# A shared preparation with 128-column units and later waits, together with a projection whose third tile runs in four column groups

## What was changed

In the preparation the values start two and the exponential one step later, fewer idle matmuls run between the values, the products of the first two orders write both 64-column halves (128 columns), the skew matrices are made one group a step (`skew(c)`) with the copy on ACT beside it, the load of the modulation weights goes from ACT's queue to SyncE's, and the store of the values is one DMA for each half. The first two inputs are loaded during the preparation, the last `basis` products move to later places, and eight matmuls that nobody reads stand in the slot ahead of the first. In the projection the third tile is computed in four column groups, each of 32 features and a quarter of the tokens, so DVE handles 64 columns of it; x1k is put in that layout by four small copies, the store is two DMAs, and the MLP's load puts the four copies together again.

```diff
-VALUES, EXPM, MODULATION, SETUP = (4, 10), 20, (46, 53), 12
+VALUES, EXPM, MODULATION, SETUP = (6, 12), 21, (46, 53), 8
@@ on_sync of prepare
-                for g in range(4):
-                    c = slice((4 * hf + g) * 512, (4 * hf + g + 1) * 512)
-                    sp.dma_start(dram["A"][:, c], vall[32 * g:32 * g + 32, hf]).then_inc(v_out, 16)
-                sp.wait_ge(v_out, 64 * hf + 64)
+                sp.dma_start(dram["A"][:, 2048 * hf:2048 * hf + 2048].rearrange("b (g n) -> g b n", g=4), vall[:, hf]).then_inc(v_out, 16)
+                sp.wait_ge(v_out, 16 * hf + 16)
...
+                if k == RAW - 1:
+                    sp.dma_start(adaw, io["adaT"].rearrange("r k (m n) -> r k m n", m=6)).then_inc(ada_in, 16)
+            for p in range(2):
+                sp.dma_start(keep["xs"][:, p], io["x"][p]).then_inc(keep["x_in"][p], 16)
@@ on_scalar of prepare
-                if s == EXPM - 2:
+                if 0 <= s - EXPM + 1 < CH:
+                    c = s - EXPM + 1
                     act.wait_ge(masks, 2)
-                    for c in range(CH):
-                        act.wait_ge(ac_sb, c + 1)
-                        nc.scalar.activation(BD[lo, CH * c:CH * c + CH, lo], Ac[lo, CH * c:CH * c + CH], ACT.Copy).then_inc(bd_act, 1)
-                    act.dma_start(adaw, io["adaT"].rearrange("r k (m n) -> r k m n", m=6)).then_inc(ada_in, 16)
+                    act.wait_ge(ac_sb, c + 1)
+                    nc.scalar.activation(BD[lo, CH * c:CH * c + CH, lo], Ac[lo, CH * c:CH * c + CH], ACT.Copy).then_inc(bd_act, 1)
@@ on_vector of prepare
-            def skew():
+            def skew(c):
                 dve.wait_ge(a_in, 64)
                 dve.wait_ge(masks, 2)
-                for c in range(CH):
-                    q = slice(CH * c, CH * c + CH)
-                    nc.vector.tensor_tensor(Ac[:, q], Ald[:, q], mask[:, None, :].broadcast_to([128, CH, D]), ALU.mult).then_inc(ac_sb, 1)
+                q = slice(CH * c, CH * c + CH)
+                nc.vector.tensor_tensor(Ac[:, q], Ald[:, q], mask[:, None, :].broadcast_to([128, CH, D]), ALU.mult).then_inc(ac_sb, 1)
...
-                if s == EXPM - 3:
-                    skew()
+                if 0 <= s - EXPM + 2 < CH:
+                    skew(s - EXPM + 2)
@@ on_tensor of prepare
-                    if k == 0:
-                        mm = nc.tensor.matmul(o[:, 0:D], BD[:, q], Ac[:, q], start=True, stop=True)
-                    elif k == 1:
-                        mm = nc.tensor.matmul(o[:, D:2 * D], BD[:, q], Ac[:, q], start=True, stop=True)
+                    if k < 2:
+                        mm = nc.tensor.matmul(o.rearrange("p (e n) -> p e n", e=2), BD[:, q], Ac[:, q:q + 1].broadcast_to([128, 2, D]),
+                                              start=True, stop=True)
...
-                elif not VALUES[0] <= s < VALUES[1] + KT:
+                elif VALUES[0] <= s < VALUES[1]:
+                    busy(2)
+                elif not VALUES[1] <= s < VALUES[1] + KT:
                     busy()
@@ on_sync of attention
-                sp.dma_start(xs[p][:], io["x"][s].rearrange("o r k t -> (o r) k t")).then_inc(x_in[p], 16)
+                if not fixed(m, 0) and not fixed(m, 1):
+                    sp.dma_start(xs[p], io["x"][s].rearrange("o r k t -> (o r) k t")).then_inc(x_in[p], 16)
...
-                sp.dma_start(x1k[p][:], x1[p][:]).then_inc(keep_in[p], 16)
+                sp.dma_start(x1k[p][:, 0:2], x1[p][:, 0:2]).then_inc(keep_in[p], 16)
+                for q in range(4):
+                    r = slice(REST * q, REST * q + REST)
+                    sp.dma_start(x1k[p][r, 2, 0:TQ], x1[p][r, 2, TQ * q:TQ * q + TQ]).then_inc(keep_in[p], 16)
...
-                sp.dma_start(dram["x2"][s].rearrange("o r k t -> (o r) k t"), x2s[p][:]).then_inc(x2_out[p], 16)
+                sp.dma_start(dram["x2"][s].rearrange("o r k t -> (o r) k t"), x2s[p][:, 0:2]).then_inc(x2_out[p], 16)
+                sp.dma_start(dram["x2r"][s].rearrange("o r (q t) -> o q r t", q=4), x2s[p][:, 2, 0:TQ]).then_inc(x2_out[p], 16)
@@ on_vector of attention
-                nc.vector.scalar_tensor_tensor(x2s[q][:, k], rb[f"pj{k}"][:, 0:T], vector(keep["gate"], m, 2 * GT, k), x1k[q][:, k],
+                t = T if k < 2 else TQ
+                nc.vector.scalar_tensor_tensor(x2s[q][:, k, 0:t], rb[f"pj{k}"][:, 0:t], vector(keep["gate"], m, 2 * GT, k), x1k[q][:, k, 0:t],
                                                ALU.mult, ALU.add).then_inc(x2_sb, 1)
@@ on_tensor of attention
-                    mm = nc.tensor.matmul(o[:, 0:T], w[:, g, c], x[:, g], start=(n == 0), stop=(n == 11))
+                    if k < 2:
+                        mm = nc.tensor.matmul(o[:, 0:T], w[:, g, c], x[:, g], start=(n == 0), stop=(n == 11))
+                    else:
+                        for q in range(4):
+                            mm = nc.tensor.matmul(o[REST * q:REST * q + REST, 0:TQ], w[:, g, 2 * R:2 * R + REST], x[:, g, TQ * q:TQ * q + TQ],
+                                                  start=(n == 0), stop=(n == 11), skip_group_check=True)
...
+                if fixed(centre, -2):
+                    for _ in range(8):
+                        nc.tensor.matmul(OP[:, 0:128], keep["ones"][:], keep["ones"][:], start=True, stop=True)
                 qkv(batch(2), 0, 0, centre)
+                if fixed(centre, -2):
+                    for q in range(12, 16):
+                        basis(q)
@@ load_pair
-    sp.dma_start(xp[:], dram["x2"][bass.ds(number(m) * 2, 2)].rearrange("b r k t -> r k b t")).then_inc(landed, 16)
+    sp.dma_start(xp[:, 0:2], dram["x2"][bass.ds(number(m) * 2, 2)].rearrange("b r k t -> r k b t")).then_inc(landed, 16)
+    for q in range(4):
+        sp.dma_start(xp[REST * q:REST * (q + 1), 2], dram["x2r"][bass.ds(number(m) * 2, 2)].rearrange("b r t -> r b t")).then_inc(landed, 16)
```

More of the change, by code:

```diff
@@ L645, in modulation_turned, with busy @@
                 mm.then_inc(mod_tr, 1)
-            def busy():
-                for _ in range(4):
+            def busy(n=4):
+                for _ in range(n):
                     nc.tensor.matmul(EP[3][:, 0:128], ident[:], ident[:], start=True, stop=True)
@@ L787, in sem @@
             return sems.enter_context(nc.semaphore(name))
-        TH = T // 2
-        xs = [sb(f"xs{p}", [R, KT, T]) for p in range(2)]
+        TH, TQ = T // 2, T // 4
+        xs = [keep["xs"][:, p] for p in range(2)]
         Gb = [sb(f"Gb{p}", [128, W]) for p in range(2)]
@@ L827, in attention @@
         rb = {u: RB[k % 3] for k, (u, _) in enumerate(ORDER)}
-        x_in = [sem("x_in0"), sem("x_in1")]
+        x_in = keep["x_in"]
         keep_in = [sem("keep_in0"), sem("keep_in1")]
@@ L908, in store @@
                 sp.wait_ge(x2_sb, at(m, 3, 3))
-                sp.dma_start(dram["x2"][s].rearrange("o r k t -> (o r) k t"), x2s[p][:]).then_inc(x2_out[p], 16)
+                sp.dma_start(dram["x2"][s].rearrange("o r k t -> (o r) k t"), x2s[p][:, 0:2]).then_inc(x2_out[p], 16)
+                sp.dma_start(dram["x2r"][s].rearrange("o r (q t) -> o q r t", q=4), x2s[p][:, 2, 0:TQ]).then_inc(x2_out[p], 16)
             for p in range(2):
-                sp.sem_inc(x2_out[p], 16)
+                sp.sem_inc(x2_out[p], 32)
             def body(batch, centre):
@@ L916, in body @@
                     for p in range(2):
-                        sp.wait_ge(x2_out[p], 32)
+                        sp.wait_ge(x2_out[p], 64)
                     load_pair(sp, dram, (None, 0), keep["xp"], keep["xf"], pair_in)
                 load(batch(3))
+                if fixed(centre, 0):
+                    sp.dma_start(keep["b1"][:], io["b1"]).then_inc(keep["b1_in"], 16)
                 take_sums(batch(-1))
@@ L928, in on_sync @@
             sp.wait_ge(ready, 2)
-            sp.dma_start(keep["b1"][:], io["b1"]).then_inc(keep["b1_in"], 16)
             slots(sp, B, 3, 2, body)
@@ L1062, in body @@
                 squares(batch(1), 1)
-                if fixed(centre, -1):
-                    basis(12)
-                    basis(14)
                 exponential(batch(-1), 3)
@@ L1092, in body @@
                 high(batch(1), 2)
+                if fixed(centre, -1):
+                    basis(8)
+                    basis(10)
                 high_halves(batch(0), 1)
@@ L1095, in body @@
                 head_squares(batch(1), 0)
+                if fixed(centre, -1):
+                    basis(12)
+                    basis(14)
                 exponential(batch(0), 1)
                 squares(batch(2), 0)
-                if fixed(centre, -2):
-                    basis(8)
-                    basis(10)
                 if fixed(centre, B):
@@ L1121, in add_x @@
                 if th == 0:
-                    wait(dve, keep_in[p], uses(m, 16, 0))
+                    wait(dve, keep_in[p], uses(m, 80, 0))
                 dve.wait_ge(d_mm, at(m, 2, th + 1))
@@ L1283, in x2_tile @@
                 if k == 0:
```

(40 more changed lines are left out.)

## What the kernel has to compute

```python
def _rotation(cond, W, b):
    v = silu(cond) @ W.T + b
    A = zeros((32, 64, 64)).at[:, iu, ju].set(v).at[:, ju, iu].set(-v)
    return expm(A)
U, _ = jnp.linalg.qr(P)                       # P: 288 x 64
R = _rotation(cond, W, b)
z = einsum('btn,nd->btd', x, U)
x = x + einsum('btd,nd->btn', einsum('btd,bde->bte', z, R) - z, U)

mod = silu(c) @ ada_w.T + ada_b               # six vectors of 288; the two gates pass tanh
h = modulate(rmsnorm(x), scale_msa, shift_msa)
q, k, v = split(h @ qkv_w.T + qkv_b)          # q and k normalised per head
o = softmax(q k^T / sqrt(18)) v
x = x + gate_msa * (o @ proj_w.T + proj_b)
h2 = modulate(rmsnorm(x), scale_mlp, shift_mlp)
x = x + gate_mlp * (gelu(h2 @ fc1_w.T + fc1_b) @ fc2_w.T + fc2_b)
```

## Where the time went without the edit

| what | value |
|---|---|
| time, median of 3 | 1346.42 us (1345.1 to 1347.82) |
| the profiled execution, its own time | 1343.43 us |
| span of its trace | 1341.7 us |
| PE busy | 1263.1 us (94%) |
| DVE busy | 1031.7 us (77%) |
| ACT busy | 886.6 us (66%) |
| POOL busy | 304.3 us (23%) |

### Its profile

One profiled execution on the slowest core, in us unless ns is written; L12 is line 12 of the kernel. 1 busy time (PEld: TensorE's weight loads), 2 busy tenths in 40 slices (PEclk: granted clock), 3 DMA queues, 4 the chain that ended last, 5 costly groups with the idle time before them and its releaser, 6 DMA issues.

```text
span 1341.7 us, 33549 instructions
## 1 busy us (share of the span) xinstructions
PE 1263.1 (94%) x11823; PEld 722.7 (54%) x11823; DVE 1031.7 (77%) x2358; ACT 886.6 (66%) x1760; POOL 304.3 (23%) x342
## 2 busy tenths in 40 slices
PE   7999858999999999999999999899999999999997
PEld 4788624555555555555555555444444444444443
DVE  4578657989999899998999999677666676666763
ACT  3468336877878778787787877755655656555562
POOL 3268311111122111122111221101212112121121
PEclk7679978999999999999999999999999999999999
DMA  8522112232232322323232221221121111211111
GB/s 179 132 69 61 38 46 65 61 115 84 91 102 72 115 82 91 98 75 115 72 101 92 81 98 48 100 66 45 44 86 46 44 43 43 74 55 43 43 44 36
DMA packets 71154, 100.45 MB, mean 75 GB/s; under 512 B 20272, under 2 KB 49104, under 8 KB 70992
## 3 DMA queue, kind: packets, MB, share of 16 engines
q1 hardware_dynamic: 70976, 97.57, 23.2%
q10 hardware_dynamic: 112, 1.99, 0.6%
HBM read 57.06 MB, written 23.07 MB: 60 GB/s over the span
## 4 chain that ended last, share of the span: by engine, by line
PE 82%; DVE 7%; issue 3%; DMA 3%; ACT 2%; SPq 1%; POOL 0%; ACTq 0%; DVEq 0%; POOLq 0%
PE scores L1826 16%; PE ring L1417 10%; PE ring L1470 9%; PE heads_out L1458 8%; PE scores L1839 7%; PE heads_out L1839 7%; PE ring L1430 5%; PE scores L1446 5%; PE scores L613 3%; PE ring L1852 2%; PE ring L1399 2%; PE ring L1387 2%; DMA space<-WT_in 1%; DVE x2s L1287 1%; PE ring L1863 1%
## 5 line engine op out<-in xcount | busy, mean ns | idle before, releaser
L968 ACT ACTIVATE pt<-scores 128x1024 f32<-128x1024 f32 x256 | 264.0, 1033 | 144.7 <-PE scores L1446 143.3
L1643 ACT ACTIVATE g<-scores,b1s 128x512 f32<-128x512 f32 x144 | 98.4, 686 | 124.2 <-PE scores L1826 123.7
L1417 PE MATMUL ring<-wh,hha 128*128 128x432 f16 x384 | 136.5, 356 | 33.7 <-DVE hha L1171 32.4
L1756 DVE CAST gh<-g 128x512 f16<-128x512 f32 x144 | 70.3, 488 | 115.3 <-ACT g L1643 114.9
L1826 PE MATMUL scores<-hh,wh 128*128 128x512 f16 x432 | 151.6, 381 | 2.7 <-DVE hh L1746 2.1
L1458 PE MATMUL heads_out<-pt,va 128*32 128x256 f32 x2048 | 137.0, 385 | 2.4 <-ACT OT L977 2.4
L1758 DVE TENSOR_TENSOR pt<-g,gh 128x512 f16<-128x512 f32 x144 | 115.9, 805 | 4.9
L1826 PE MATMUL scores<-hh,wl 128*128 128x512 f16 x288 | 109.8, 381 | 0.0
L1826 PE MATMUL scores<-hl,wh 128*128 128x512 f16 x288 | 109.8, 381 | 0.0
L1470 PE MATMUL ring<-oh,wh 128*128 128x256 f16 x384 | 105.6, 275 | 1.7 <-DVE ol L1277 1.6
L1470 PE MATMUL ring<-ol,wh 128*128 128x256 f16 x384 | 104.7, 273 | 0.0
(11 more groups left out here) (270 smaller groups left out, 3146.4 us busy)
## 6 DMA issues: line engine op xcount, KB each, us to landing
recs<-recs_d SPq DMA_DIRECT2D x128, 128.0 KB, 2.6
xs<-x_in SPq DMA_DIRECT2D x32, 384.0 KB, 3.2
x1k<-x SPq DMA_DIRECT2D x32, 384.0 KB, 2.9
x_d<-x2s SPq DMA_DIRECT2D x32, 384.0 KB, 2.4
y_out<-ys SPq DMA_DIRECT2D x32, 256.0 KB, 2.8
Gb<-G SPq DMA_DIRECT2D x64, 96.0 KB, 3.0
xp<-x_d SPq DMA_DIRECT2D x8, 768.0 KB, 4.8
pt<-x_d SPq DMA_DIRECT2D x8, 768.0 KB, 4.6
```

Of the source, the lines that this page charges most:

```text
L968: nc.scalar.activation(pt[hp % 4][:].rearrange("p e k t -> p (e k t)"), SP[hp % 2][:].rearrange("p e n -> p (e n)"), ACT.Exp).then_inc(p_s ...
L1417: mm = nc.tensor.matmul(o[:, 0:432], x[p][:, k, 128 * t:128 * t + 128], w[:, k, c], start=(n == 0), stop=(n == 6))
L1643: nc.scalar.activation(g[j % 3][:], H1[j % 3][:], ACT.Gelu_apprx_tanh, bias=b1[:, j:j + 1], scale=1.0 / WS).then_inc(g_sb, 1)
L1756: nc.vector.tensor_copy(gh[:, j], g[j % 3][:]).then_inc(gh_sb, 1)
```

## Measured

New time over old: 1.0343, so slower.

The changed kernel takes 1391.15 us (median of 4 runs, 1386.88 to 1399.16) against 1345.76 us of the kernel before in the same session: ratio 1.0343, 95% interval 1.03 to 1.0386. It is slower by 45 us. The forecast direction was right, but the time lies above the range.

What follows compares the result with a forecast made beforehand. The prediction took the step chain to bound the preparation and the reciprocals' loop the attention's slots: 1346 - 18 (preparation) + 31 (about 1 us over 31 slots) = 1359 us. It gave 1358 us, range 1322 to 1384.

Steps and rivals of the forecast that it cites:

- The loop through the reciprocals: Attention: DVE's normalisation waits on this loop without slack to speak of, held three times for 1.7 us in all.
- The size of the push: Attention, SyncE's queue: five more DMA issues push the write of the reciprocals back by about 2.2 us.
- What takes the push up again: Attention: smaller transfers and idle time on DVE take up perhaps 1.1 us, leaving about 1 us a slot.
- PE's shorter third tile becomes a longer wait: Attention's projection: perhaps 0.8 us a slot shorter on PE, which already waits for DVE 26 times in 27 slots.
- The 0.2 us a slot that DVE was to save: Attention's projection: DVE itself saves about 0.2 us on the 64-column tile.
- The preparation gains 18 us: Preparation's step chain: 20 us off, less one unit at the end that comes a step later, 18 us.
- ten steps saved from the lower clock: Preparation, PE's matmuls after the pause: about ten slow steps each gain up to 1.1 us.
- the pause around the skew matrices: Preparation: a stop of some 5 us shrinks by about 4 us, by spreading skew work and moving ACT's DMA.
- the earlier loads and the moved products: Preparation: earlier input load and moved basis products, counted within the 20 us off without a figure of their own.
- The rival in the prediction: Attention: the queue overlaps its issues, reciprocals arrive in time, 0.2 us a slot gained, 1322 us; chance of faster 0.34.

Runs made afterwards that it cites:

- the preparation's part alone: Changed kernel with the projection's part taken back (one copy x1k, one store, third tile over all 128 rows and 256 columns): 1336.66 us, ratio 0.9945 to the kernel before.

## Afterwards

### Why the prediction was right in direction and wrong in size

The main cause of the loss is four small DMA issues ahead of a transfer that the slot depends on. They copy the third tile of the rotated input into its new layout, and stand in SyncE's queue between the store of a finished sequence and the write of the softmax reciprocals. Each takes 0.59 us of that queue, 0.63 us with the gap to the next, so the write starts 2.5 us later for them, and a loop that had hardly any slack becomes the limit of every slot: store, reciprocals to DRAM, spread back, DVE's normalisation, what ACT and DVE do behind it in their fixed order, next store. Two runs show it from both sides: with these copies made by GpSimd the changed kernel took 1339.72 us in place of 1391.15, and the kernel before took 1391.89 us in place of 1346.23 with nothing but four unused copies of that size added at that place. In the traces the attention, which the whole change made 58.3 us longer, was 49.8 us shorter without the four issues, and 45.5 us longer with the four unused ones. The copies were taken out and put in, not moved: that they would cost nothing behind the reciprocals is not shown.

Point by point:

- **The loop through the reciprocals sets the slot: right.** The prediction read it from a wait at DVE's normalisation that was small in the sum (1.7 us over 27 slots), and said that the chain of before runs through it. That chain does so in two slots from 288 to 320 us, but not in those from 560 to 602 us, where it is PE's work; the loop was a close second. A wait of nearly nothing at a consumer does not say that its producer is far from critical. Here the data came just in time: in one slot of before the last of the four spreads is issued at 589.4 us and a spread lands 2.8 us after its issue (median), so at about 592.2 us by this estimate, and the normalisation begins at 592.32 us without waiting. In the changed kernel the same wait is 46.0 us.
- **The size of the push: wrong, this is the step that failed first.** The push is the time by which the write of the reciprocals starts later. The prediction put five more issues at 0.43 us each, the price of the four issues that spread the reciprocals, 2.2 us in all. From the start of the store to the start of the reciprocals' write it was 1.06 us (584.54 to 585.60 us in the trace before) and became 4.46 us (586.21 to 590.67 us): 3.4 us more. The four copies take 2.6 us until the write starts, and the second store, issued in 0.67 us, the other 0.8 us with its gaps. An issue is not priced by its bytes: 8 KB copies took 0.59 us of the queue, the 256 KB copy beside them 0.52 us.
- **What takes the push up again: a little too low.** The prediction took 1.1 us off for smaller transfers and DVE's idle time, and it was 1.5 us: 3.4 us became 1.9 us a slot. Of this 0.9 us is the reciprocals' write, which landed sooner (1.6 us from issue to the spread's start, 2.5 us before); what takes up the other 0.6 us was not measured piece by piece. So the attention lost 58.3 us and not 31.
- **PE's shorter third tile becomes a longer wait: right.** The prediction put the saving on PE at 0.8 us a slot. The third tile's matmuls took 0.49 us for the last sequence, in place of 1.31 us (36 matmuls of the three tiles in 3.93 us before), and PE's wait for DVE at the next `qkv` rose from 16.0 to 46.7 us. With the copies on GpSimd this wait was still 43.0 us and a slot took 21.0 us, as before. The 0.2 us a slot that DVE was to save did not show in the time either: that run took 1339.72 us, and the kernel with the preparation's part of the change alone 1336.66 us.
- **The preparation gains 18 us: too much, the second step that failed.** With the preparation's part alone the kernel took 1336.66 us against 1346.23, 9.6 us less (3 to 12 us by the interval), and the first transposes of the attention's heads came 9.0 us earlier. Since the fastest runs of the two are 1332.97 and 1330.23 us, even this gain is not one that every run shows. The prediction counted ten steps saved from the lower clock, 1.1 us each, the pause around the skew matrices shortened by 4 us, and some 5 us for the earlier loads and the moved products, which it did not work out; it did not allow for a longer stretch at the lower clock ahead of the pause. (Its 1.90 and 1.09 us set a unit of 64 columns beside one of 128; at the lower clock a unit of 128 took 2.00 us, so the price of a slow step stands.) The granted clock in stretches of before (us, busy times of PE, its weight loads, DVE, ACT and POOL, clock, DMA share, GB/s):

```profile
22.00:39.00 17.00, 16.03 (x109) 8.20 (x106) 7.50 (x31) 6.19 (x21) 0.00 (x0) 0.50 0.50 112
...
50.00:79.00 29.00, 29.00 (x170) 26.60 (x171) 15.42 (x58) 14.37 (x44) 13.20 (x14) 0.50 0.42 107
```

and of the kernel with the preparation's part alone:

```profile
24.00:51.00 27.00, 21.41 (x131) 12.31 (x132) 9.23 (x40) 6.43 (x22) 0.00 (x0) 0.51 0.25 56
51.00:77.00 26.00, 24.71 (x245) 21.80 (x243) 20.29 (x80) 18.64 (x60) 15.26 (x22) 0.99 0.78 198
```

The second slow stretch at 0.50 (1.2 GHz) is gone, as predicted: after the pause the clock is 0.99. Which of the edits did that, the 128 columns or the shorter work around the skew matrices, was not separated. But the first stretch lasts to 51 us and not to 39, so 46 us at the lower clock became 27; the matmuls of the values, which stand in it, went on to 45 us in place of 34. At 2.7 us a slow step against 1.6 us, these 19 us are seven steps, and some 8 us gained at 1.1 us each, not 11. Little of the pause was saved: the store of the values as one DMA takes 5.85 us until the read can start, against 3.04 us for four, and a weight piece is on the chain for 8.2 us. The steps end at 133.0 us (138.8 us before), and what lies between them and those first transposes gives another 3 us. How much each of these waits costs is not settled: with four stores of the values again the trace was earlier, but the time, 1337.26 us, could not be told from 1336.66.

- **The rival in the prediction** was that the queue overlaps its issues, so that the reciprocals arrive in time and the time falls to 1322 us. The kernel before with four unused copies added excludes it: the copies are issued from 593.72 to 596.29 us and the write starts at 596.40 us, when the issues ahead of it have ended.

The Trainium skill's page "DMA: Bandwidth & Descriptors", section "Issuing engines are not separate DMA queues", says that issuing from several engines saves only the time that the sequencer takes to initiate a DMA, "which is usually small relative to the DMA itself". Here that time was not small: 0.59 us of queue for an 8 KB copy that landed 1.8 us after its issue, and four of them ahead of the reciprocals cost 46 to 51 us over 32 sequences. The same page of the Trainium skill, section "Rules for kernel authors", advises to coalesce many small transfers into one large one. The four copies of 8 KB fit that, as each took more of the queue than the copy of 256 KB beside them, though no run joined them. The store of the values went the other way: as one DMA of 256 KB it held up the read of the skew matrices for 5.85 us, as four of 64 KB for 3.04 us.

### What to carry to other kernels

Before adding DMAs to a queue, look at what the same queue issues next and who waits for that: here an issue took 0.4 to 0.7 us of the queue, not in proportion to its size, and the transfer behind it that a whole slot waited for paid for it. A consumer that hardly waits can still be on a loop without slack, so follow the loop once round (store, write, read back, use, and the work that stands behind the use in each engine's order) and compare its length with the period. Work saved on an engine that already waits for another in each period turns into a longer wait, and a layout that needs extra copies to feed it then costs and gives nothing back.

### What the runs showed of the hardware that was not expected

- The issue time on SyncE's queue did not follow the size: 0.59 us for 32 rows of 64 columns (8 KB), 0.52 us for 128 rows of 512 (256 KB), 0.67 us for a store of 32 KB to a rearranged place, 0.38 us for a store of 256 KB, and 0.41 us (median) for each of the spreads of 128 KB.
- One DMA that stored the 256 KB of half the values took 5.85 us from its issue until the read behind it could be issued; four DMAs for the same data took 3.04 us together with their issues. Why is not shown; the 16 DMA engines were busy 0.20 of the time in the one case and 0.37 in the other.
- In the last sequence forty-eight matmuls in four column groups, each of 32 weight columns and 64 moving columns, took 0.49 us, against 1.31 us for twelve of 128 and 256 columns (24 in 2.62 us).
